# Four GNN layers with pre-norm: ScalarE makes the 512-column part of the centred rows of L2 and L3, and W2's products with high rows stand ahead of those with low rows

### Which function is being tuned?

```python
def _layernorm(x, axis=-1, eps=1e-05):
    m = jnp.mean(x, axis=axis, keepdims=True)
    v = jnp.var(x, axis=axis, keepdims=True)
    return (x - m) / jnp.sqrt(v + eps)

h = jnp.maximum(_layernorm(x, axis=-1), 0.0)
x = x + L0(h)      # attention over 16 heads with an edge mask, seven 1024x1024 weights
h = jnp.maximum(_layernorm(x, axis=-1), 0.0)
x = x + L1(h)      # a sparse 1024x1024 weight from the edges, and a bias
h = jnp.maximum(_layernorm(x, axis=-1), 0.0)
x = x + L2(h)      # A2 @ (h @ W.T + b), A2 the normalized adjacency
h = jnp.maximum(_layernorm(x, axis=-1), 0.0)
x = x + L3(h)      # A3 @ (relu(A3 @ (h @ W1) + b1) @ W2) + b2, 1024 -> 256 -> 1024
```

### Which lines change?

Three things are changed. In `norm_and_scale` VectorE writes part 2 of `u`, the reciprocal, `a_s` and part 1; part 0, 512 columns, is written by ScalarE after its root, as Relu of the PSUM part plus the negated mean, which ScalarE makes first in a one-column instruction and waits for. Each part of `u` has a semaphore of its own instead of a count over an order of parts. For W2, TensorE waits for the high rows only and makes, per part, the four products of high rows (both tiles, high and low weights), then waits for the low rows and makes the two products with those; before, the three products of a tile stood together behind the wait for its low rows.

```diff
--- before.py
+++ after.py
@@ -154,6 +154,7 @@
         nmx = sb("nmx", [N, H])
         sm = sb("sm", [N, H])
         rs = sb("rs", [N, H])
+        minus_mean = sm[:, 0:4]
         u1t = sb("u1t", [N, N])
         hid = u[:, 0:MID]
 
@@ -177,10 +178,8 @@
         PARTS = [(0, MID, MID + HALF), (1, MID + HALF, D), (2, 0, MID)]
         SL = [slice(a, b) for _, a, b in PARTS]
 
-        U_ORDER = (2, 0, 1)
-
         def part_of(kt):
-            return next(n for n, i in enumerate(U_ORDER) if PARTS[i][1] <= kt * P < PARTS[i][2])
+            return next(i for i, (_, a, b) in enumerate(PARTS) if a <= kt * P < b)
 
         def part_ps(i):
             bank, a, b = PARTS[i]
@@ -364,6 +363,12 @@
                 act.wait_ge(ev(f"mv{i}"), 1)
                 act.activation(std[:, i:i + 1], mv[:, i, 1:2], ACT.Sqrt, bias=eps_t[0:N, :]).then_inc(ev(f"std{i}"), 1)
 
+            def centred_part(i, key):
+
+                act.activation(minus_mean[:, i:i + 1], mv[:, i, 0:1], ACT.Copy, scale=-1.0).then_inc(ev(f"minus{i}"), 1)
+                act.wait_ge(ev(f"minus{i}"), 1)
+                act.activation(u[:, SL[0]], part_ps(0), ACT.Relu, bias=minus_mean[:, i:i + 1]).then_inc(ev(f"u0_{key}"), 1)
+
             root(0)
             act.wait_ge(ev("row_in"), 16)
             act.activation(erow, erow_i, ACT.Copy).then_inc(ev("erow"), 1)
@@ -416,11 +421,13 @@
             act.wait_ge(ev("tr_u1"), 1)
             act.activation(u1t[:], ps[0:N, 4, 0:N], ACT.Copy).then_inc(ev("u1t"), 1)
             root(2)
+            centred_part(2, "ah2")
             leading_ps("ah2", KT, 2)
             split(("W", 3))
             split(("W1", 0))
             split(("W2", 0))
             root(3)
+            centred_part(3, "ah3")
             leading_ps("ah3", KT, 2)
             act.wait_ge(ev("hid_mm"), 1)
             for k in range(2):
@@ -637,12 +644,12 @@
 
                 aggregate(i, 3)
                 dve.wait_ge(ev(f"mv{i}"), 1)
-                for n, part in enumerate(U_ORDER):
-                    if n == 1:
+                for part in (2, 1):
+                    dve.tensor_scalar(u[:, SL[part]], part_ps(part), mv[:, i, 0:1], 0.0, ALU.subtract, ALU.max)\
+                       .then_inc(ev(f"u{part}_{key}"), 1)
+                    if part == 2:
                         reciprocal_std(i)
                         dve.tensor_scalar(a_s[:], at[:], rstd[:, i:i + 1], None, ALU.mult).then_inc(ev(f"as_{key}"), 1)
-                    dve.tensor_scalar(u[:, SL[part]], part_ps(part), mv[:, i, 0:1], 0.0, ALU.subtract, ALU.max)\
-                       .then_inc(ev(f"u_{key}"), 1)
 
 
             norm_and_scale(2, a2t, "ah2")
@@ -718,7 +725,7 @@
                             last = mm(acc, zp[:, kt, :], w[:, t, a:b], False, False, shared=True)
                 last.then_inc(parted_used, 1)
 
-            def last_chunks(chunks, z, outs, part_done, z_ready=None):
+            def last_chunks(chunks, z, outs, part_done):
 
                 for oi, (acc, a, b) in enumerate(outs):
                     for c in chunks:
@@ -726,8 +733,6 @@
                         for t in range(TPC):
                             if oi == 0:
                                 wait_split(c, t)
-                                if z_ready:
-                                    pe.wait_ge(z_ready, t + 1)
                             kt = TPC * c[1] + t
                             for pi, (zp, w) in enumerate(pairs):
                                 stop = c == chunks[-1] and t == TPC - 1 and pi == len(pairs) - 1
@@ -902,7 +907,7 @@
                 for b in range(4):
                     for k in range(2):
                         kt = 2 * b + k
-                        pe.wait_ge(ev(f"u_{key}"), part_of(kt) + 1)
+                        pe.wait_ge(ev(f"u{part_of(kt)}_{key}"), 1)
                         last = pair_of_halves(4 + b, k, u, kt)
                     last.then_inc(ev(f"{key}_mm"), 1)
 
@@ -932,8 +937,18 @@
             for k in range(2):
                 pe.wait_ge(ev("hid"), k + 1)
                 mm(ps[:, 4 + k, 0:N], hid[:, k * P:(k + 1) * P], a3t[:], True, True).then_inc(ev("ag_mm"), 1)
-            last_chunks([("W2", 0)], "ag", [(part_ps(i), a, b) for i, (_, a, b) in enumerate(PARTS)], ev("W2_part"),
-                        z_ready=ev("ag_l"))
+            for t in range(TPC):
+                wait_split(("W2", 0), t)
+            (zh, hi), (_, lo), (zl, _) = operands(("W2", 0), "ag")
+            for n, (_, a, b) in enumerate(PARTS):
+                for t in range(TPC):
+                    pe.wait_ge(ev("ag_h"), t + 1)
+                    for w in (hi, lo):
+                        mm(part_ps(n), zh[:, t, :], w[:, t, a:b], False, False, shared=True)
+                for t in range(TPC):
+                    pe.wait_ge(ev("ag_l"), t + 1)
+                    last = mm(part_ps(n), zl[:, t, :], hi[:, t, a:b], False, t == TPC - 1, shared=True)
+                last.then_inc(ev("W2_part"), 1)
 
 
 # ---- launch: one core; weights and inputs laid out, nothing computed ----
```

### What does the profiler show before the change?

The page is one execution under the profiler, slowest core; times in us unless marked ns, Lnnn a source line. Parts: engine busy times, 40 slices in busy tenths (PEclk is TensorE's granted clock), DMA queues, the critical chain, the costliest instruction groups (busy, mean ns, idle before and its releaser), DMA issues.

```text
span 130.1 us, 4500 instructions
## 1 busy us (share of the span) xinstructions
PE 122.2 (94%) x2037; PEld 112.4 (86%) x2037; DVE 73.1 (56%) x148; ACT 45.6 (35%) x85; POOL 24.7 (19%) x55
## 2 busy tenths in 40 slices
PE   3999999989999989999999999999998899999980
PEld 3987999989998989999999999988796788787870
DVE  2658999902331050122853197779837899448641
ACT  4156900000016000000592569787911397004200
POOL 5018799800086000000054000000000000000000
PEclk9999999999999999999999999999999999999999
DMA  3999999999999999999959998999910000000004
GB/s 119 372 424 410 406 416 423 411 418 399 426 413 418 413 428 393 400 406 403 406 184 385 395 353 335 348 378 416 426 71 0 0 5 0 0 0 0 5 0 121
DMA packets 5853, 36.83 MB, mean 283 GB/s; under 512 B 1181, under 2 KB 1278, under 8 KB 1482
## 3 DMA queue, kind: packets, MB, share of 16 engines
q1 hardware_dynamic: 5138, 36.38, 70.1%
q10 hardware_dynamic: 696, 0.17, 0.6%
HBM read 36.15 MB, written 0.39 MB: 281 GB/s over the span
## 4 chain that ended last, share of the span: by engine, by line
PE 90%; DVE 5%; issue 2%; POOL 1%; ACT 0%; POOLq 0%; DVEq 0%
PE ps L668 87%; DVE u L644 2%; PE ps L829 1%; DVE stats L475 1%; PE ps L857 1%; DVE mv L479 1%; DVE a_s L643 0%; DVE xa L662 0%; DVE rstd L483 0%; DVE u L626 0%; PE ps L803 0%; POOL ident L264 0%; DVE a_s L629 0%; DVE set_a_lo L471 0%; ACT set_a_hi L358 0%
## 5 line engine op out<-in xcount | busy, mean ns | idle before, releaser
L668 PE MATMUL ps<-h_t,raw 128*64 128x96 f32 x768 | 32.8, 246 | 0.4 <-issue 0.3
L668 PEld LDWEIGHTS ps<-h_t,raw 128*64 128x64 f32 x768 | 32.0, 137 | 1.3 <-issue 1.0
L451 DVE TENSOR_TENSOR w_lo<-raw,w_hi 128x2048 fp32r<-128x2048 f32 x10 | 22.6, 2287 | 4.1 <-ACT w_hi L351 4.1
L351 ACT ACTIVATE w_hi<-raw 128x2048 fp32r<-128x2048 f32 x10 | 18.9, 1909 | 6.0 <-DMA raw<-weights 5.1
L393 ACT ACTIVATE arena<-arena,nmx 96x96 f32<-96x96 f32 x16 | 5.7, 361 | 22.1 <-DVE nmx L596 22.1
L668 PE MATMUL ps<-q_t,raw 128*64 128x96 f32 x256 | 11.4, 247 | 0.7 <-issue 0.7
L668 PEld LDWEIGHTS ps<-q_t,raw 128*64 128x64 f32 x256 | 10.8, 137 | 1.2 <-issue 1.0
L668 PE MATMUL ps<-ident 128*128 128x128 f32 x50 | 9.0, 351 | 2.1 <-POOL digit L269 2.1
L668 PE MATMUL ps<-k_t,raw 128*64 128x96 f32 x256 | 11.0, 246 | 0.0
L668 PE MATMUL ps<-z_t,raw 128*64 128x96 f32 x256 | 11.0, 246 | 0.0
L668 PEld LDWEIGHTS ps<-k_t,raw 128*64 128x64 f32 x256 | 10.7, 137 | 0.1
(11 more groups left out here) (144 smaller groups left out, 160.8 us busy)
## 6 DMA issues: line engine op xcount, KB each, us to landing
raw<-weights SPq DMA_DIRECT2D x34, 1024.0 KB, 8.2
xa<-x SPq DMA_DIRECT2D x1, 384.0 KB, 3.5
out<-xa SPq DMA_DIRECT2D x1, 288.0 KB, 2.6
out<-xa ACTq DMA_DIRECT2D x1, 96.0 KB, 2.1
xa<-bias_rows SPq DMA_DIRECT2D x2, 16.0 KB
bt<-bias_t ACTq DMA_DIRECT2D x1, 24.0 KB, 12.9
ecol_i<-edge_cols ACTq DMA_DIRECT2D x1, 18.0 KB, 3.6
arena<-edge_rows ACTq DMA_DIRECT2D x1, 12.0 KB
```

What stands on the lines that cost most here:

```text
L351: act.activation(w_hi[:, i % SPLIT_RING, s], raw[:, raw_slot(c), s], ACT.Copy)\
L451: dve.tensor_tensor(w_lo[:, i % SPLIT_RING, s], raw[:, raw_slot(c), s], w_hi[:, i % SPLIT_RING, s].bitcast(f32), ALU.subtract)\
L668: return pe.matmul(o, l, r, start=start, stop=stop, skip_group_check=shared)
```

### How long did it take before?

| | before |
|---|---|
| time, median of 3 runs | 132.64 us (131.65 to 133.96) |
| the profiled execution | 131.93 us, span 130.1 us |
| TensorE matmul (PE) busy | 122.2 us, 94% |
| VectorE (DVE) busy | 73.1 us, 56% |
| ScalarE (ACT) busy | 45.6 us, 35% |
| chain that ended last | PE 90%, DVE 5%, issue 2%, POOL 1% |

### Did it help?

New time over old: 0.9907, so faster.

| | before | after |
|---|---|---|
| time, median of 22 runs each | 132.12 us (131.44 to 133.96) | 130.94 us (130.36 to 133.75) |
| the profiled execution, its span | 131.93 us, 130.1 us | 131.44 us, 129.7 us |
| L2's mean to the start of the last copy out of PSUM, by the chain of waits | 127.13 - 101.03 = 26.10 us | 126.73 - 101.60 = 25.13 us |

The ratio is 0.9907, 95% interval 0.9879 to 0.9936: 1.23 us less of 132.12 (0.85 to 1.60 us). It is taken over the fast runs alone, so that its 1.23 us are not quite the 1.18 us between the two medians. That is faster beyond the measurement's uncertainty and within 2%. L2's mean is the VectorE instruction `mv` that ends the row statistics ahead of L2. Between it and the last copy, the only stretch in which the program differs, the traces differ by 0.97 us, inside that interval.

The account below looks back on a forecast made before the run. The prediction took a serial chain of TensorE, VectorE and ScalarE in the links between layers to bound the kernel. Gains of 0.25 + 0.25 + 0.3 = 0.8 us of 132.64 gave 131.8 us, range 130.7 to 132.9.

Parts of the forecast that it names:

- a serial chain of three engines: Between layers TensorE, VectorE and ScalarE wait in turn; elsewhere TensorE runs without a gap, so only shortening a link helps.
- when the 512 columns arrive: In L2's link TensorE idles 0.30 us for columns coming at about 102.82; ScalarE would deliver them at about 102.58.
- each link: Links ahead of L2 and L3: nearly all of TensorE's 0.30 us wait goes, a gain of 0.25 us in each.
- The terms of ScalarE's chain: L2's link: root ends 101.60, one-column instruction, 512-column pass, two hand-overs of some 0.04 us; end about 102.58, TensorE ready 102.56.
- The negated mean: ScalarE in the link, after the root: another one-column instruction, 0.30 us.
- The pass: ScalarE's 512 columns in the link: 0.60 us, at 0.85 ns a column, from 192 columns in 0.33 us and 2,048 in 1.90.
- W2 at about 0.3 us: W2's start: gain of VectorE's 0.27 us subtraction and part of the hand-overs, about 0.3 us in all.
- four products with high rows: At W2's start these, some 0.9 us, cover VectorE's subtraction of 0.27 us and part of the hand-overs.
- The way to the other side: ScalarE ends later than VectorE did, 0.15 us late per layer, no W2 gain: 133.0 us; chance of over 2% slower 0.02.
- the sum: Whole kernel: 0.25 for L2, 0.25 for L3, 0.3 for W2, together 0.8 us of 132.64, so 131.8 us.

### Why was the prediction right?

The main cause of the gain: TensorE no longer waits for the 512 centred columns in the links ahead of L2 and L3 (0.33 and 0.32 us by the two traces), nor for the low rows ahead of W2's products (0.30 us). A link is the stretch between one layer's last product and the next layer's first, in which TensorE, VectorE and ScalarE wait for each other in turn. From L2's mean, the VectorE instruction that ends the row statistics ahead of L2, to the last copy out of PSUM the kernel takes 25.13 us instead of 26.10, 0.97 less. The median went from 132.12 to 130.94 us, ratio 0.9907 (0.9879 to 0.9936), which is 1.23 us with an interval that reaches from 0.85 to 1.60.

The prediction said that a serial chain of three engines bounds the kernel in the links, and that only a shorter link moves the end. That a shorter link moves the end is shown: with ScalarE's part alone that stretch lost 0.66 us, with W2's order alone 0.31 us, and the two add up to the 0.97 of both; nothing was given back in front of a later weight. That nothing else could move it was not tested.

It said that what counts in a link is when the 512 columns arrive. That is shown from both sides. When ScalarE took 256 other columns and VectorE kept the 512, TensorE waited 0.30 us as before and the stretch was 26.10 us, the same as before. When ScalarE's pass over the 512 columns was put off by two one-column instructions, TensorE waited 0.36 us for ScalarE, and the two layers' gain was gone.

It put each link at 0.25 us, nearly all of a wait of 0.30 us; 0.33 and 0.32 were measured. The whole wait went, and a little more: before, the loads of the aggregation took 0.36 us for eight, the wait of 0.30 us and 1.02 us for twenty-four, 1.68 us together; without the break all thirty-two took 1.35 us. The terms of ScalarE's chain were mis-sized, in opposite directions. The negated mean was taken as 0.30 us behind the end of the root; it took 0.19 us and began 0.20 us after the root began, 0.09 us before the root's end. The pass was taken as 0.60 us, by extrapolation from instructions without a per-row bias; it took 0.68. On one column the traces show such a difference too: the root, with a per-row bias, took 0.29 us, the negated mean, without one, 0.19. Together the pass ended 1.10 us after the root began and not 1.28, so it came before TensorE was ready instead of just after, by about 0.14 us. The Trainium skill, in ScalarE: Activation LUTs, What ACT_TABLE_LOAD costs, gives 280 ns and 0.833 ns a column for an instruction whose bias is a per-row operand, 186 ns in place of the 280 where scale and bias are immediates, and an overlap of about 93 ns between neighbours. An estimate by that page is 0.71 us for the pass and 0.19 us for the negated mean; the trace has 0.68 and 0.19, and an overlap of 0.29 - 0.20 = 0.09 us.

It put W2 at about 0.3 us; 0.30 was measured. The reason was stated wider than needed: four products with high rows were said to cover VectorE's subtraction, which makes the low rows. With W2's products in the order of before, and only the wait for the low rows moved to stand ahead of the third product, the first product began as early and no product waited; the stretch lost 0.29 us. Two products of 0.23 us are enough, so the gain comes from where the wait stands, and the new order adds at most the 0.02 us between the two traces.

The way to the other side that the prediction named, ScalarE ending later than VectorE did, did not happen. It was not far off: in the run with the late pass the columns came 0.46 us later after the mean than with the change, and the two layers together took 0.78 us longer, 0.39 each, so the margin was about 0.1 us.

The predicted time, 131.8 us, lies 0.9 us above the measured one, and little of that is the mechanism: the sum was 0.8 where the traces show 0.97, 0.17 short. Another 0.52 us is the start of the sum, a median of three runs, 132.64, where 22 runs give 132.12. What is left, 132.12 - 0.97 = 131.15 against 130.94, is within the interval, and no run separates it from chance.

### What carries over to other kernels?

In a chain of hand-overs, look for the operand whose arrival ends a wait of the engine that bounds the stretch, and move that one to the engine that is idle then; relieving the busy engine of some other piece of equal kind was worth nothing here. The Trainium skill, in Perfetto Trace Analysis, Optimizing Scalar/DVE Operations, says that breaking up instructions may let work be completed sooner where ScalarE or VectorE are not saturated but cause bubbles on other engines. The condition holds in the trace of before, with VectorE busy for 56% and a wait of TensorE of 0.30 us; the remedy was another, a pass moved whole to ScalarE, and no run here shows what breaking it up would give. And put each wait directly ahead of the first instruction that reads the data: moving one semaphore wait by two products gave W2's 0.3 us without any new order.

### What was not expected of the hardware?

The time at which L2's mean is ready varied from 100.89 to 102.26 us over seven traced executions of seven kernels, although the program up to that point has the same work in all of them. In the changed kernel one wait of TensorE of 0.60 us at 62.99 us, during the weights' stream, lies behind its late mean: at 52.44 it was 0.34 us ahead of the kernel before, and behind the wait it was 0.57 us late. The trace with the latest mean, 102.26, has such a wait of 0.60 us at 73.67. The profile names no releaser for either, so the cause stays open. That scatter is larger than the change's 0.97 us, so two single spans (130.1 and 129.7) could not have told what the change did. The stretch behind the mean does not share it: the two kernels that both keep all three waits took 26.10 us each, and the two that lose only the wait ahead of W2 took 25.79 and 25.81.
